# Expert choice split over two attention steps, row counting moved, and expert shares computed a step earlier

### What does this kernel compute?

```python
# B=128, S=64, D=128; 16 heads of 8; E=8 experts, H=352, top-k 2
x = x + tanh(g_xattn) * xattn(layernorm(x), ctx)   # q @ Wq + bq, kv @ Wkv + bkv, masked softmax, @ Wo + bo
xf = layernorm(x).reshape(T, D)
logits = xf @ gate_w.T
tw, ti = top_k(logits, 2)
tw = softmax(tw)
cw = zeros((T, E)).at[arange(T)[:, None], ti].add(tw)
for e in range(E):
    h = silu(xf @ w1[e].T) * (xf @ w3[e].T)
    out = out + cw[:, e:e + 1] * (h @ w2[e].T)
x = x + tanh(g_ffn) * out
```

### Which lines change?

In the attend stage `choose` runs once for each of the two picks: pick 0 at offset 6, pick 1 at offset 7. VectorE's `read_places` goes from the middle of the step to its end, and what followed in it (spreading the places over the picks) becomes `spread_places` at offset 8, with the scaling of the gap. TensorE's counting goes from the head of the step to behind the value matmuls. Filling goes to offset 9, sending to 10, and the stage drains over 13 steps. In the expert stage the share and the target row of a unit are computed at the head of the next step instead of at the end of the one after it. The table has 71 units (the largest sum of rounded-up counts), and since 71 is no multiple of the unrolling of 8, the last seven units are written out behind the loop.

```diff
--- before.py
+++ after.py
@@ -38,7 +38,7 @@
 UNROLL1, UNROLL2, UNROLL3, UNROLL4 = 4, 8, 8, 4
 
 
-AT_CHOOSE, AT_PLACE, AT_FILL, AT_SEND = 6, 7, 8, 9
+AT_CHOOSE, AT_PLACE, AT_SPREAD, AT_FILL, AT_SEND = 6, 7, 8, 9, 10
 
 E, H, TOPK = 8, 352, 2
 CHUNKS = 3
@@ -48,7 +48,7 @@
 NULL_ROW = E * REGION
 ROW = D + 4
 TRASH = TOPK * TOKENS
-UNITS = TOPK * TOKENS // UNIT + E
+UNITS = (TOPK * TOKENS + E * (UNIT - 1)) // UNIT
 BELOW_ALL = -3e38
 MAGIC = 0x5F3759DF
 
@@ -234,7 +234,7 @@
                 with eng.Fori(self.peeled, self.units // self.unroll) as i:
                     for j in range(self.unroll):
                         step(i, j)
-                for m in range(self.units, self.units + lag):
+                for m in range(self.units // self.unroll * self.unroll, self.units + lag):
                     step(m // self.unroll, m % self.unroll)
 
             def live(self, i, j, lag=0):
@@ -332,7 +332,7 @@
 
             experts(sp, 0, unit_step)
             for s in range(4):
-                sp.wait_ge(y_sent[s], UNITS // 4 * 2 * 16)
+                sp.wait_ge(y_sent[s], (UNITS + 3 - s) // 4 * 2 * 16)
 
             def y_step(i, j):
                 s, n = j % 4, i * UNROLL4 + j
@@ -474,36 +474,38 @@
             rank = const(C_RANK, E).unsqueeze(1).to_broadcast([P, RG, E])
             spread = lambda v: v.unsqueeze(2).to_broadcast([P, RG, E])
 
-            def choose(i, j):
-
-                g, s = group_of(i, j, AT_CHOOSE), group_slot(j, AT_CHOOSE)
+            def choose(i, j, k):
+
+                at = AT_PLACE if k else AT_CHOOSE
+                g, s = group_of(i, j, at), group_slot(j, at)
                 if g is None:
                     return
-                dve.tensor_scalar(mv2[s][:, :, 1], mv2[s][:, :, 1], EPS, None, ALU.add).then_inc(mv2_ready, 1)
-                for k in range(TOPK):
-                    left, top, pick = ((logits[s][:, :, :], best[:, :], picked[:, :]) if k == 0
-                                       else (rest[:, :, :], second[:, :], rows[s][:, :, D + 3]))
-                    dve.tensor_reduce(top, left, AX.X, ALU.max)
+                left, top, pick = ((logits[s][:, :, :], best[:, :], picked[:, :]) if k == 0
+                                   else (rest[:, :, :], second[:, :], rows[s][:, :, D + 3]))
+                if k == 0:
+                    dve.tensor_scalar(mv2[s][:, :, 1], mv2[s][:, :, 1], EPS, None, ALU.add).then_inc(mv2_ready, 1)
+                dve.tensor_reduce(top, left, AX.X, ALU.max)
+                dve.drain()
+                dve.tensor_tensor(work[:, 0], left, spread(top), ALU.is_equal)
+                dve.drain()
+                dve.tensor_tensor(work[:, 0], work[:, 0], rank, ALU.mult)
+                dve.drain()
+
+                if k == 1 and past(g, 2):
+                    dve.wait_ge(scattered[s], (i * (UNROLL2 // 8) + (j - AT_PLACE) // 8) * RG * TOPK * 16)
+                dve.tensor_reduce(pick, work[:, 0], AX.X, ALU.max)
+                dve.drain()
+                dve.tensor_tensor(chosen[:, k], rank, spread(pick), ALU.is_equal)
+                dve.drain()
+                if k == 0:
+                    dve.scalar_tensor_tensor(rest[:, :, :], chosen[:, 0], BELOW_ALL, left, ALU.mult, ALU.add)
+                else:
+                    dve.tensor_tensor(either[:, 0:RG, :], chosen[:, 0], chosen[:, 1], ALU.add)
+                    dve.tensor_tensor(gap[:, :], second[:, :], best[:, :], ALU.subtract)
                     dve.drain()
-                    dve.tensor_tensor(work[:, 0], left, spread(top), ALU.is_equal)
-                    dve.drain()
-                    dve.tensor_tensor(work[:, 0], work[:, 0], rank, ALU.mult)
-                    dve.drain()
-
-                    if k == 1 and past(g, 2):
-                        dve.wait_ge(scattered[s], (i * (UNROLL2 // 8) + (j - AT_CHOOSE) // 8) * RG * TOPK * 16)
-                    dve.tensor_reduce(pick, work[:, 0], AX.X, ALU.max)
-                    dve.drain()
-                    dve.tensor_tensor(chosen[:, k], rank, spread(pick), ALU.is_equal)
-                    dve.drain()
-                    if k == 0:
-                        dve.scalar_tensor_tensor(rest[:, :, :], chosen[:, 0], BELOW_ALL, left, ALU.mult, ALU.add)
-                        dve.drain()
-                dve.tensor_tensor(either[:, 0:RG, :], chosen[:, 0], chosen[:, 1], ALU.add)
-                dve.tensor_tensor(gap[:, :], second[:, :], best[:, :], ALU.subtract)
-                dve.drain()
-                halves = either[:, 0:RG, :].rearrange("p (a b) e -> p a b e", b=2)
-                dve.tensor_tensor(in_two[:, :, :], halves[:, :, 0, :], halves[:, :, 1, :], ALU.add).then_inc(either_ready, 1)
+                    halves = either[:, 0:RG, :].rearrange("p (a b) e -> p a b e", b=2)
+                    dve.tensor_tensor(in_two[:, :, :], halves[:, :, 0, :], halves[:, :, 1, :], ALU.add).then_inc(either_ready, 1)
+                dve.drain()
 
             def read_places(i, j):
 
@@ -515,18 +517,18 @@
                                   base[:, :].unsqueeze(1).to_broadcast([P, RG, E]), ALU.add)
                 dve.drain()
                 dve.tensor_tensor(base[:, :], aux[:, AUX_T:AUX_T + E], base[:, :], ALU.add).then_inc(place_read, 1)
-                dve.drain()
+
+            def spread_places(i, j):
+
+                g, s = group_of(i, j, AT_SPREAD), group_slot(j, AT_SPREAD)
+                if g is None:
+                    return
                 for k in range(TOPK):
                     dve.tensor_tensor(work[:, k], chosen[:, k], place[:, :, :], ALU.mult)
                 dve.drain()
                 dve.tensor_reduce(place_of[:, :, :], work[:, :, :, :], AX.X, ALU.add)
                 dve.drain()
 
-            def scale_gap(i, j):
-
-                g, s = group_of(i, j, AT_PLACE), group_slot(j, AT_PLACE)
-                if g is None:
-                    return
                 dve.tensor_copy(index[s][:, :, :], place_of[:, :, :])
                 dve.wait_ge(rstd2_ready, g + 1)
                 dve.tensor_tensor(gap[:, :], gap[:, :], rstd2[s][:, :], ALU.mult).then_inc(gap_ready, 1)
@@ -558,7 +560,6 @@
                     for half in range(2):
                         dve.tensor_reduce(neg_max[s][:, half * HEADS:half * HEADS + HEADS],
                                           scores[half].rearrange("p (h k) -> p h k", k=S), AX.X, ALU.max, negate=True).then_inc(max_ready, 1)
-                read_places(i, j)
                 if attend.live(i, j, 3):
                     n, g, q = m - 3, group_slot(j, 3), 2 * ((j - 3) % 4)
                     dve.wait_ge(o_done, n + 1)
@@ -573,9 +574,10 @@
                     for p in range(2):
                         dve.bn_aggr(mv2[g][:, q + p, :], stats2[:, p, :])
                     dve.drain()
-                scale_gap(i, j)
+                for k in range(TOPK):
+                    choose(i, j, k)
+                spread_places(i, j)
                 fill_rows(i, j)
-                choose(i, j)
                 if attend.live(i, j, 2):
                     n, s = m - 2, j % 2
                     dve.wait_ge(av_done, n + 1)
@@ -588,6 +590,7 @@
                     if past(n, 2):
                         dve.wait_ge(o_done, n - 1)
                     dve.tensor_tensor(o_t[s][:, :], bank[6][:, 0:2 * P], rsum[:, :], ALU.mult).then_inc(o_ready, 1)
+                read_places(i, j)
 
             attend(dve, AT_SEND + 3, attend_step)
 
@@ -633,12 +636,24 @@
 
             def expert_step(i, j):
                 t = i * UNROLL3 + j
+                if experts.live(i, j, 1):
+                    u, s4 = t - 1, (j - 1) % 4
+                    if experts.reached(i, j, 5):
+                        use = i * (UNROLL3 // 4) + (j - 1) // 4
+                        dve.wait_ge(y_sent[s4], use * 2 * 16)
+                    dve.tensor_scalar(is_second[:, :], meta[s4][:, :, 3], unit_rank[:, bass.ds(u, 1)], None, ALU.is_equal)
+                    dve.drain()
+                    dve.tensor_tensor(y_index[s4][:, :], meta[s4][:, :, 0], is_second[:, :], ALU.add)
+                    dve.tensor_tensor(share_of[s4][:, :], meta[s4][:, :, 2], is_second[:, :], ALU.mult)
+                    dve.drain()
+                    dve.tensor_tensor(share_of[s4][:, :], share_of[s4][:, :], meta[s4][:, :, 1], ALU.add).then_inc(index_ready, 1)
                 if experts.live(i, j):
                     s4 = j % 4
                     if experts.reached(i, j, 4):
                         dve.wait_ge(y_ready, t - 3)
                     dve.wait_ge(row_loaded[s4], (i * (UNROLL3 // 4) + j // 4 + 1) * 16)
                     dve.tensor_copy(meta[s4][:, :, :], row_in[s4][:, :, D:D + 4])
+                    dve.drain()
                     dve.wait_ge(high_ready, t + 1)
                     dve.tensor_tensor(w_rest[j % 2][:, :], w_in[s4][:, :], w_high[j % 2][:, :], ALU.subtract).then_inc(rest_ready, 1)
                     dve.wait_ge(row_copied, t + 1)
@@ -652,19 +667,7 @@
```

(43 more changed lines are left out.)

### What did one profiled run look like?

The page is one execution under the profiler, slowest core; times in us unless marked ns, Lnnn a source line. Parts: engine busy times, 40 slices in busy tenths (PEclk is TensorE's granted clock), DMA queues, the critical chain, the costliest instruction groups (busy, mean ns, idle before and its releaser), DMA issues.

```text
span 788.4 us, 23140 instructions
## 1 busy us (share of the span) xinstructions
PE 610.1 (77%) x7485; PEld 493.5 (63%) x7486; DVE 485.0 (62%) x1573; ACT 370.1 (47%) x840; POOL 416.3 (53%) x401
## 2 busy tenths in 40 slices
PE   2988869797979787887600899999999999999600
PEld 1666546565656565565400888888888888888600
DVE  2344336867778685877550666667667666676455
ACT  2444436454747364654410555555655555555300
POOL 4666411236757473746666256656556566565600
PEclk9999969989999898998855799999999999999955
DMA  4233211111212121211332655554554555554199
GB/s 148 81 108 106 69 56 41 42 40 60 71 51 75 56 75 41 78 53 38 102 114 70 187 159 147 142 159 134 153 152 138 156 145 142 156 139 125 40 319 320
DMA packets 78730, 88.42 MB, mean 112 GB/s; under 512 B 11041, under 2 KB 62626, under 8 KB 78370
## 3 DMA queue, kind: packets, MB, share of 16 engines
q1 hardware_dynamic: 61506, 65.16, 28.6%
q0 software_dynamic: 8704, 18.11, 7.0%
q10 hardware_dynamic: 8448, 4.20, 1.8%
HBM read 56.75 MB, written 24.44 MB: 103 GB/s over the span
## 4 chain that ended last, share of the span: by engine, by line
PE 27%; DVE 26%; issue 15%; ACT 9%; DVEq 9%; DMA 5%; POOL 3%; POOLq 3%; ACTq 1%; SPq 1%
ACT w_high L762 7%; DVE hidden_t L653 5%; DVE neg_max L559 4%; PE psum L857 4%; PE psum L850 4%; PE psum L917 4%; DVEq L661 4%; DMA arena<-expert_out 3%; PE psum L872 3%; DVE w_rest L643 3%; PE psum L926 3%; POOL sorted_rows L405 2%; PE psum L900 2%; PE psum L968 2%; DVE share_of L665 1%
## 5 line engine op out<-in xcount | busy, mean ns | idle before, releaser
L417 POOL DMA_INDIRECT expert_out<-y_out,y_index x144 | 183.0, 1271 | 135.6 <-ACT y_out L778 111.2
L405 POOL DMA_INDIRECT sorted_rows<-rows,index x128 | 124.9, 976 | 43.6 <-issue 37.8
L968 PE MATMUL psum<-xt_high,w_high 128*128 128x256 f32 (+1 forms) x432 | 129.4, 300 | 20.9 <-DVE xt_rest L645 19.8
L968 PE MATMUL psum<-xt_high,w_rest 128*128 128x256 f32 (+1 forms) x432 | 122.6, 284 | 0.0
L968 PE MATMUL psum<-xt_rest,w_high 128*128 128x256 f32 (+1 forms) x432 | 121.8, 282 | 0.0
L643 DVE TENSOR_TENSOR w_rest<-w_in,w_high 128x704 fp32r<-128x704 f32 x72 | 64.2, 892 | 82.3 <-ACT w_high L762 82.3
L737 ACT ACTIVATE arena<-psum 128x1024 f32<-128x1024 f32 x64 | 65.6, 1025 | 94.1 <-PE psum L857 92.1
L978 PE MATMUL psum<-w_sb,hidden_t 128*128 x864 | 108.0, 275 | 0.1
L778 ACT ACTIVATE y_out<-psum,share_of 128x128 f32<-128x128 f32 x144 | 45.1, 364 | 132.3 <-DVE share_of L665 131.9
L978 PEld LDWEIGHTS psum<-w_sb,hidden_t 128*128 128x128 f32 x864 | 102.4, 191 | 0.3 <-issue 0.3
L968 PEld LDWEIGHTS psum<-xt_high,w_high 128*128 128x128 f32 (+1 forms) x432 | 78.3, 181 | 36.3 <-issue 34.9
(11 more groups left out here) (150 smaller groups left out, 955.6 us busy)
## 6 DMA issues: line engine op xcount, KB each, us to landing
w_in<-in_w SPq DMA_DIRECT2D x72, 352.0 KB, 3.2
row_in<-sorted_rows SPq DMA_DIRECT2D x72, 132.0 KB
arena<-expert_out SPq DMA_DIRECT2D x16, 512.0 KB, 6.7
x_all<-in_x SPq DMA_DIRECT2D x16, 256.0 KB, 3.0
arena<-in_ctx SPq DMA_DIRECT2D x16, 256.0 KB, 2.8
q_ring<-q_all SPq DMA_DIRECT2D x32, 128.0 KB
k_mask<-k_all SPq DMA_DIRECT2D x128, 32.0 KB
out<-x_all ACTq DMA_DIRECT2D x16, 256.0 KB, 6.4
```

The lines of the kernel that those rows point to most:

```text
L405: pool.indirect_dma_start(sorted_rows, bass.IndirectOffsetOnAxis(ap=index[s][:, k, q:q + 1], axis=0), rows[s][:, q, :], None).then_inc(sca ...
L417: pool.indirect_dma_start(expert_out, bass.IndirectOffsetOnAxis(ap=y_index[s][:, h:h + 1], axis=0), y_out[s][:, h, :], None).then_inc(y_se ...
L968: last = pe.matmul(bank[1 + n][0:width, k * UNIT:k * UNIT + UNIT], w_part[s][:, at:at + width], x_part[s][:, :], start=k == 0 and m == 0, ...
```

### How long did it take before?

| | before |
|---|---|
| median of three runs | 792.18 us (791.78 to 794.5) |
| the profiled execution | 790.61 us, span 788.4 us |
| busy TensorE, VectorE, ScalarE, GpSimd | 77%, 62%, 47%, 53% |
| attend stage, first score reduction to last scatter landed | 104 us to 431 us |
| expert stage, first row load to last scatter landed | 433 us to 750 us |
| one expert choice, from its first instruction to its last | 288.98 us to 293.58 us |
| scatters of a group to sorted rows (L405) | 16 of 0.976 us busy, 1.26 us apart |
| TensorE counting a group's rows (L883 to L888) | 293.72 us to 294.55 us |
| granted clock of TensorE, mean of the run | 0.908 |

### What was expected?

It took a TensorE-VectorE ring to bound attention and a ScalarE-VectorE ring the expert stage. Attend -22, tail +6, shares -21 and one unit fewer -4 took 792 to 751 us; it said 752, range 738 to 768.

### What happened to the run time?

Run time went down by 7.2%.

The changed kernel took 735.19 us (median of four executions, 731.88 to 739.42) against 792.3 us before; the ratio is 0.9277 with a 95% interval of 0.9226 to 0.9329. The forecast was 752 us with a range of 738 to 768, so the direction was right and the gain, 57 us, was larger than the 40 us forecast.

A forecast was written before the change was run, and what follows sets the result against it.

The forecast's parts named there:

- TensorE waits 0.31 us a unit: Expert stage: shares at the head make TensorE the bound, 4.26 - 0.31 = 3.95 us a unit; 70 times 0.31 is -21 us.
- The ring, its members and the new bound: Expert stage: ScalarE waits 1.87 us a unit for VectorE's shares, delaying its weight copy and VectorE's rest; TensorE bounds afterwards.
- TensorE did not set the unit before: Expert stage before: a separate ring of ScalarE and VectorE takes 4.26 us a unit, and TensorE waits for its result.
- the attend stage loses 22 us in seven groups: Attend stage: a group falls from 35.9 to 32.6 us, 3.2 us less, seven times: -22 us.
- TensorE's new wait for the second pick: Attend stage: TensorE waits for the choice's second half at the new counting point, estimated 2 us.
- the counting: Attend stage: after waiting for the choice's second half, TensorE counts for 1.1 us.
- the step with the spreading: Attend stage: spreading the places costs perhaps 0.5 us.
- the tail gives back 6 us: Attend stage's end: rows sent one step later, scatters back to back, last group queues behind the one before: +6 us.
- one unit fewer is 4 us and the straight-line code costs nothing: Expert stage: one unit fewer gives -4 us; straight-line code for the last seven units costs nothing visible.
- The way to a slower kernel: Both stages: no attend gain, tail +10 us, another ring holds 4.26 us a unit: 798 us; slower by over 0.5%: 0.03.
- its other conditions: Attend stage: TensorE waits for the second half as long as for the places; scatter tail grows by a 10 us step.

### Why was the prediction right in direction and too small in size?

**The main cause of the measured gain is the place of the shares in the expert stage.** Before, ScalarE scaled a unit's output only when VectorE had computed the shares, and VectorE did that at the end of its step, behind the products; ScalarE's next weight copy came after the scaling, and VectorE's next work after that copy. This ring (each member waits for the one before it, and the last releases the first of the next unit) took 4.26 us for each unit, with no matmul in it. With the shares at the head of the step it is open, and TensorE sets 3.69 us. With only the shares put back at the end of the step the changed kernel took 775.07 us instead of 735.19 us: 40 of the 57 us. With only the expert stage changed, the kernel before took 747.61 us instead of 791.64 us.

- *The forecast that TensorE waits 0.31 us a unit, so that the unit falls to 3.95 us and 70 units give 21 us.* This is the step that failed. The ring, its members and the new bound were right; the term was mis-sized. The unit fell to 3.69 us, by 0.57 us, which is 40 us in 70 units and accounts for the 19 us by which this term missed; the whole forecast of 752 us missed by 17 us. The idle time in the profile starts at the shown end of the matmul before (0.38 us for two transposes), but when nothing holds it, the next matmul starts 0.13 us after the transposes' start. Before, it started 0.69 us after, and the difference is the real cost of the wait: 0.56 us. The same holds for the up matmuls, shown as 0.28 us each and 0.12 us apart: the bound of the engine is the sum of the distances between starts. From the transposes to the first up matmul it is 0.13 us, through the 18 up matmuls 2.22 us and through the 12 records of the down matmuls 1.33 us, 3.68 us together. The Trainium skill, page "TensorE: Matmul & The Clock Gate", section "Step-by-step: what each phase is for", says that the drain of one matmul overlaps the filling of the next, so that the gap back to back is shorter than the latency; this trace agrees (0.12 us between starts, 0.28 us shown).
- *The forecast that TensorE did not set the unit before.* This held. TensorE's busy share of 93% in the expert stage of the kernel before (74.11 of 80 us) looks like a bound. Leaving out six of the 30 large matmuls that the trace records in a unit, with the shares at their old place, left the unit at 4.25 us and the kernel at 772.8 us, beside 775.07 us with all of them; with the shares at the head the same cut shortened the unit from 3.69 to about 3.2 us and gave 694.94 us instead of 735.19 us (one execution each of the kernels with the cut; 32 of these 40 us lie in the expert stage). The Trainium skill, page "Perfetto Trace Analysis", section "Identifying the Most-Contended Engine", warns that TensorE's busy share doesn't measure how near it is to its limit. The page puts it down to pipelined instructions that look smaller in the trace; here the measured distances show the opposite sign, since the shown durations overlap and make the engine look nearer to its limit: 93% shown, where 3.69 of 4.26 us is 87%.
- *The forecast that the attend stage loses 22 us in seven groups.* The size nearly held. The stretch from the first to the last score reduction lost 18.9 us in the profiled execution; in the five kernels with this attend stage it was 238.8 to 251.0 us against 265.3 us before, so by those the loss is between 14 and 27 us. A group went from 35.9 to 33.3 us, where 32.6 us were forecast; the terms that the forecast named add up to 27.3 + 2 + 1.1 + 0.5 = 30.9 us, so part of the 32.6 us was laid on without a named cause. TensorE's new wait for the second pick was estimated at 2 us and took 16.3/7 = 2.3 us; the counting, forecast at 1.1 us, took 0.69 us from its first start to the next work's; and the step with the spreading took 6.8 us, no more than a plain step.
- *Which part of it brings the gain.* With both picks in one step again and the counting left at its new point, the kernel took 739.65 us. TensorE's wait didn't go away then, it moved to the attention output (15.5 us in seven groups). So the split is worth about 4.5 us by the medians, not clear of their spread. The larger part of the stage's 12 us comes with the later counting and reading and with the filling one step later, which were not tried apart. The forecast had laid its gain on both without telling them apart.
- *The forecast that the tail gives back 6 us.* It gave back 5.5 us: from the last score reduction to the first rows of the expert stage it is 64.3 us before and 69.8 us after. The last group's scatters begin 41.8 us after the last score reduction before and 47.3 us after the change, and take 17.7 us in both, so all of it lies ahead of them, as the later sending would have it.
- *The forecast that one unit fewer is 4 us and the straight-line code costs nothing.* This held. With 72 units instead of 71 the changed kernel's expert stage took 278.0 us instead of 274.0 us. That is one unit, and nothing for the code.
- *The way to a slower kernel, in which another ring holds the unit at 4.26 us,* did not occur, nor did its other conditions: TensorE waited 2.3 us a group where it had waited 3.7 us for the places, and the tail grew by 5.5 us and not by 10 us. The next bound behind TensorE showed at about 3.2 us when six matmuls were taken out; that it is VectorE, then 90% busy, is likely and not shown.

Set together from the measured terms, most of them from one profiled execution of each kernel: 792.3 - 18.9 + 5.5 - 40 - 4 + 2.2 (ahead of the touched code) = 737 us, against 735.19 us measured.

### What carries over to other kernels?

Where one engine's small result stands behind its large work in a step and another engine's next large work stands behind its use, trace the ring from one execution to the next and add up its members; if their sum is the period, moving the small piece ahead of the large work can open it; here that cost nothing that shows. Price the engine that takes over by the distances between the starts of its instructions when nothing holds them, not by busy time less shown idle time: pipelined matmuls overlap, and a wait is partly hidden under the shown tail of the one before. And when a choice is split over two steps, look where its consumer waits afterwards, since the wait may only move.

### What was not expected of the hardware?

The attend stage is not equally long in all executions of the same code. In five kernels whose attend stage is that of the changed kernel, the distance from one choice to the next was between 32.0 and 34.0 us. The one with 32.0 us (six matmuls of a unit left out in the expert stage, shares at the head) had a granted clock of 1.00 and 0.98 in the stretches 150 to 250 and 250 to 350 us; the profiled changed kernel, with 33.3 us, had 0.98 and 0.91, and the one with 34.0 us (shares put back) 0.93 and 0.91. Four windows of the changed kernel in order of time; columns are the window and its length, then busy time of TensorE, its weight loads, VectorE, ScalarE and GpSimd, the granted clock, DMA share and GB/s:

```profile
219.60:222.60 3.00, 1.02 (x17) 0.37 (x16) 2.62 (x7) 1.02 (x1) 2.54 (x4) 1.00 0.15 47
222.90:224.60 1.70, 1.65 (x14) 1.54 (x14) 1.39 (x4) 0.19 (x1) 1.40 (x2) 1.00 0.12 40
224.60:228.60 4.00, 4.00 (x45) 3.03 (x44) 2.55 (x5) 1.68 (x4) 2.23 (x3) 0.57 0.26 89
228.60:233.00 4.40, 4.40 (x103) 2.90 (x102) 3.44 (x15) 2.91 (x5) 0.79 (x2) 1.00 0.10 29
```

TensorE waited 2.33 us for the second pick, ran 1.7 us at the full 2.4 GHz and then spent most of the next 4 us at 1.2 GHz, where eight transposes took 1.97 us instead of 1.09 us. A wait of 2.54 us in the group before had no such fall behind it. What decides whether one follows was not tried; it fits that the changed kernel's executions spread over 7.5 us and those of the kernel before over 4.3 us (790.17 to 794.5), but that link is only argued.
